# First group of a conditioned attention kernel: x1 made in transposed form, weights turned per output block, wv turned by VectorE and DMA

### What does this kernel compute?

```python
def layer0(x, idx, weights):                  # weights: 200 x 64 x 64
    return x + einsum('bct,bcd->bdt', x, weights[idx])

def layer1(x, cond, Wq, Wk, Wv, Wo):          # each 512 x 512
    q, k, v = (heads(einsum('bsd,ed->bse', x, W)) for W in (Wq, Wk, Wv))
    q = q * minimum(cond, 4.0)
    scores = where(causal, einsum('bhqd,bhkd->bhqk', q, k) / sqrt(32), lowest)
    out = einsum('bhqk,bhkd->bhqd', softmax(scores), v)
    return x + einsum('bsd,ed->bse', unheads(out), Wo)

out = layer1(layer0(x), cond, Wq, Wk, Wv, Wo)
```

### What was edited?

The first group's x1 is produced transposed directly by matmuls that hold x stationary and move the chosen weights (`first_x1T`); the untransposed x1 is made as well, later, by `first_layer(0)` after the first query block. A weight is now turned per block of output features, so that query block j needs only block j of wq; two blocks of wq are turned ahead of the first projection, the others between projections. wv is no longer turned by TensorE: VectorE turns its 32x32 blocks, 16 DMAs move them, and ScalarE and VectorE split the result. Loads are issued in another order and on other queues. The first group's orders of work change on every engine. The diff, cut to its core:

```diff
--- before.py
+++ after.py
...
-    PROLOGUE = "wq0 wq1 wq2 wq3 t0 t1 t2 t3".split()
-    FIRST = ("wk0 q0 wk1 q1 wk2 q2 wk3 q3 wv0 k0 wv1 k1 wv2 k2 wv3 k3 wo0 v0 wo1 v1 wo2 v2 v3 wo3").split()
+    PROLOGUE = "wq0 wq1".split()
+    FIRST = "q0 wq2 q1 wq3 q2 wk0 q3 wk1 k0 wk2 k1 wk3 k2 k3 v0 wo0 v1 wo1 v2 wo2 v3 wo3".split()
...
+        def load_one_w(engine, g, b, loaded):
+            a, h, m = b // 4, b // 2 % 2, b % 2
+            s = engine.value_load(idx[0:1, bass.ds(g * GB + b, 1)], min_val=0, max_val=NCOND - 1)
+            engine.dma_start(w_sb[h * HALF:(h + 1) * HALF, a, m, :],
+                             cond_w[bass.ds(s, 1)].rearrange("o c d -> (o c) d")).then_inc(loaded, 16)
...
             sp.dma_start(idx[:, :], idx_v).then_inc(idx_loaded, 16)
+            for a in range(2):
+                for h in range(2):
+                    sp.dma_start(x_sb[h * HALF:(h + 1) * HALF, a], x_v[0, h, :, a]).then_inc(x0_loaded, 16)
             sp.wait_ge(idx_loaded, 16)
-            load_w(0, range(0, GB, 2), w0_loaded)
-            for h in range(2):
-                sp.dma_start(x_sb[h * HALF:(h + 1) * HALF, 1], x_v[0, h, :, 1]).then_inc(x0_loaded[1], 16)
-            sp.wait_ge(w0_loaded[GB - 1], 16)
+            load_w(0, W0_SP, w0_loaded)
             sp.dma_start(raw["wk"], w_chunks["wk"]).then_inc(raw_loaded["wk"], 16)
...
             sp.dma_start(raw["wv"], w_chunks["wv"]).then_inc(raw_loaded["wv"], 16)
...
+                    load_w(g + 1, W1_SP if sec.first else range(2), [w_loaded] * GB)
+                if sec.first:
+                    move_wv()
+                else:
...
+            def load_wq(j):
+                act.dma_start(raw["wq"][:, j, :], w_chunks["wq"][:, j, :]).then_inc(wq_loaded[j], 16)
+
+            load_wq(0)
+            load_wq(1)
+            act.wait_ge(idx_loaded, 16)
+            for b in W0_ACT:
+                load_one_w(act, 0, b, w0_loaded[b])
+            load_wq(2)
+            load_wq(3)
...
+                copy(wT_h[k][:, :, j * P:(j + 1) * P],
+                     work[:, sec.bank(f), :].rearrange("q (c e) -> q c e", c=C)).then_inc(high_done, 1)
+
+            def x1T_high_0(c):
+                act.wait_ge(xT_full, c + 1)
+                copy(x1T_h[:, c, :].rearrange("q (a h e) -> q h a e", a=2, h=2), xT_banks(c)).then_inc(x1T_high, 1)
...
+            def wv_hi(c):
+                act.wait_ge(wv_moved, 16 * R * R)
+                copy(wT_h["wv"][:, c, :].rearrange("q (p i b) -> q i p b", p=PAIRS, b=B32),
+                     x1T[:, c, :].rearrange("q (i p b) -> q i p b", p=PAIRS, b=B32)).then_inc(wv_high, 1)
...
             def first_section(sec):
-                for j in range(C):
-                    weight_high(sec, "wk", j)
-                for c in range(3):
-                    weight_high(sec, "wv", c)
-                    k_copy(sec, c)
-                weight_high(sec, "wv", 3)
+                x1_copy(0, 0, 0)
+                x1_copy(0, 0, 1)
+                weight_high(sec, "wq", 2)
+                x1_copy(0, 0, 2)
+                x1_copy(0, 0, 3)
+                weight_high(sec, "wq", 3)
+                weight_high(sec, "wk", 0)
+                weight_high(sec, "wk", 1)
+                k_copy(sec, 0)
+                weight_high(sec, "wk", 2)
+                k_copy(sec, 1)
+                weight_high(sec, "wk", 3)
                 for p in range(PAIRS):
                     x1_copy(1, 1, p)
+                for c in range(C):
+                    wv_hi(c)
+                k_copy(sec, 2)
+                k_copy(sec, 3)
                 exp(0, 0)
-                k_copy(sec, 3)
+                v_copy(sec, 0)
+                weight_high(sec, "wo", 0)
                 exp(0, 1)
-                weight_high(sec, "wo", 0)
-                v_copy(sec, 0)
+                v_copy(sec, 1)
                 weight_high(sec, "wo", 1)
-                v_copy(sec, 1)
+                v_copy(sec, 2)
                 weight_high(sec, "wo", 2)
-                v_copy(sec, 2)
                 exp(0, 2)
                 v_copy(sec, 3)
                 x1T_hi(1, 0)
                 weight_high(sec, "wo", 3)
-                exp(0, 3)
                 for c in range(1, C):
                     x1T_hi(1, c)
+                exp(0, 3)
...
+                nc.vector.tensor_tensor(wT_l[k][:, :, j * P:(j + 1) * P],
+                                        work[:, sec.bank(f), :].rearrange("q (c e) -> q c e", c=C),
+                                        wT_h[k][:, :, j * P:(j + 1) * P].bitcast(F32), ALU.subtract
                                         ).then_inc(emptied[sec.bank(f)], 1)
...
+            def x1T_low_0(c):
+                dve.wait_ge(x1T_high, c + 1)
+                nc.vector.tensor_tensor(x1T_l[:, c, :].rearrange("q (a h e) -> q h a e", a=2, h=2), xT_banks(c),
+                                        x1T_h[:, c, :].bitcast(F32).rearrange("q (a h e) -> q h a e", a=2, h=2),
+                                        ALU.subtract).then_inc(x1T_low, 1)
...
+            def turn_wv(c):
+                if c == 0:
+                    dve.wait_ge(raw_loaded["wv"], 16)
+                nc.vector.transpose(turned_x1[:, :, c, :], raw["wv"][:, c, :].rearrange("q (j a) -> q j a", a=B32)
+                                    ).then_inc(wv_turned, 1)
+
+            def wv_lo(c):
+                dve.wait_ge(wv_high, c + 1)
+                nc.vector.tensor_tensor(wT_l["wv"][:, c, :].rearrange("q (p i b) -> q i p b", p=PAIRS, b=B32),
+                                        x1T[:, c, :].rearrange("q (i p b) -> q i p b", p=PAIRS, b=B32),
+                                        wT_h["wv"][:, c, :].bitcast(F32).rearrange("q (p i b) -> q i p b", p=PAIRS,
+                                                                                 b=B32),
+                                        ALU.subtract).then_inc(wv_low, 1)
...
             def first_section(sec):
+                q_scale(sec, 0)
+                weight_low(sec, "wq", 2)
+                q_scale(sec, 1)
+                weight_low(sec, "wq", 3)
+                turn_wv(0)
+                turn_wv(1)
+                q_scale(sec, 2)
+                weight_low(sec, "wk", 0)
+                turn_wv(2)
+                turn_wv(3)
+                q_scale(sec, 3)
+                weight_low(sec, "wk", 1)
+                weight_low(sec, "wk", 2)
+                weight_low(sec, "wk", 3)
+                add_eye(1)
                 for c in range(C):
-                    weight_low(sec, "wk", c)
-                    q_scale(sec, c)
-                weight_low(sec, "wv", 0)
-                add_eye(1)
-                weight_low(sec, "wv", 1)
-                weight_low(sec, "wv", 2)
+                    wv_lo(c)
+                for p in range(PAIRS):
+                    turn_x1(1, 1, p)
                 mask_scores(0, 0)
                 max_rows(0, 0)
                 mask_scores(0, 1)
-                weight_low(sec, "wv", 3)
                 max_rows(0, 1)
-                for p in range(PAIRS):
-                    turn_x1(1, 1, p)
                 sum_rows(0, 0)
                 weight_low(sec, "wo", 0)
                 sum_rows(0, 1)
                 weight_low(sec, "wo", 1)
                 mask_scores(0, 2)
                 max_rows(0, 2)
+                turn_prob(0, 0)
                 mask_scores(0, 3)
                 max_rows(0, 3)
-                turn_prob(0, 0)
+                turn_prob(0, 1)
                 weight_low(sec, "wo", 2)
-                turn_prob(0, 1)
-                sum_rows(0, 2)
                 x1T_lo(1, 0)
                 weight_low(sec, "wo", 3)
-                sum_rows(0, 3)
+                sum_rows(0, 2)
                 for c in range(1, C):
                     x1T_lo(1, c)
+                sum_rows(0, 3)
...
-                    last = nc.tensor.transpose(bank[:, c * P:(c + 1) * P], raw[k][:, c, j * P:(j + 1) * P], ident[:, :])
...
+            def first_x1T(c):
+
+                if c == 0:
+                    pe.wait_ge(w_ready, 1)
+                    pe.wait_ge(x0_loaded, 64)
+                if c == 3:
+
+                    pe.wait_ge(x1T_low, 1)
+                banks = av if c == 2 else score[:, c % 3 * 2:c % 3 * 2 + 2, :]
+                for a in range(2):
+                    for m in range(2):
+                        for h in range(2):
+                            last = nc.tensor.matmul(banks[:, h, (2 * a + m) * S:(2 * a + m + 1) * S],
+                                                    x_sb[h * HALF:(h + 1) * HALF, a, m, c * P:(c + 1) * P],
+                                                    w_sb[h * HALF:(h + 1) * HALF, a, m, :], start=True, stop=True)
+                last.then_inc(xT_full, 1)
...
             def first_layer(g):
 
...
                 if not (isinstance(g, int) and g == 0):
                     pe.wait_ge(x_loaded, g * 64)
-                    pe.wait_ge(masked, g * C - 2).then_inc(layering, 1)
```

(154 more changed lines are left out.)

10 lines of the change are left out of this document (removed).

### What did one profiled run look like?

The page is one execution under the profiler, slowest core; times in us unless marked ns, Lnnn a source line. Parts: engine busy times, 40 slices in busy tenths (PEclk is TensorE's granted clock), DMA queues, the critical chain, the costliest instruction groups (busy, mean ns, idle before and its releaser), DMA issues.

```text
span 464.6 us, 13709 instructions
## 1 busy us (share of the span) xinstructions
PE 443.6 (95%) x5860; PEld 352.1 (76%) x5860; DVE 280.8 (60%) x345; ACT 130.5 (28%) x209; POOL 129.3 (28%) x77
## 2 busy tenths in 40 slices
PE   7789988999999999999969999999999999999997
PEld 6467666878878788878858788887888788888885
DVE  2434788296646876297632877447763887447752
ACT  3412524142212340142301423114401324113310
POOL 3000543063302460054300543015510444006600
PEclk9999998999999999999979999999999999999999
DMA  7840135203460145303451024510434024300242
GB/s 192 285 92 1 32 75 136 47 1 86 121 162 11 32 117 152 78 4 70 136 149 28 1 67 117 164 31 23 115 123 115 6 61 123 95 3 1 63 122 91
DMA packets 39291, 38.66 MB, mean 83 GB/s; under 512 B 8962, under 2 KB 25410, under 8 KB 39234
## 3 DMA queue, kind: packets, MB, share of 16 engines
q1 hardware_dynamic: 36706, 36.16, 29.4%
q10 hardware_dynamic: 2400, 1.57, 1.3%
q0 software_dynamic: 128, 0.07, 0.1%
HBM read 13.66 MB, written 8.39 MB: 47 GB/s over the span
## 4 chain that ended last, share of the span: by engine, by line
PE 87%; DVE 4%; SPq 3%; issue 2%; DMA 2%; ACT 2%; DVEq 0%
PE work L685 55%; PE work L717 19%; PE score L742 5%; PE av L757 4%; PE score L665 3%; DVE prob L485 1%; DMA w_sb<-in_L_cond_weights_dram 1%; DVE rowmax L492 1%; SPq L187 1%; SPq L194 1%; SPq L195 1%; DVE QT L477 1%; DVE x1T_l L469 1%; DMA probT<-probT 0%; ACT x L317 0%
## 5 line engine op out<-in xcount | busy, mean ns | idle before, releaser
L288 POOL TENSOR_TENSOR prob<-prob,rowmax 128x1024 f32<-128x1024 f32 x32 | 61.6, 1926 | 268.5 <-DVE rowmax L492 268.5
L293 POOL TENSOR_TENSOR prob<-prob,rowinv 128x1024 f32<-128x1024 f32 x32 | 63.3, 1981 | 38.6 <-DVE rowinv L498 38.6
L685 PE MATMUL work<-x1T_h,wqT_l 128*128 128x512 f32 x128 | 53.5, 418 | 5.5 <-issue 4.1
L317 ACT ACTIVATE KT<-work 128x512 f32<-128x512 f32 x32 | 19.1, 598 | 133.4 <-PE work L685 133.4
L685 PE MATMUL work<-wvT_h,x1T_l 128*128 128x512 f32 x128 | 51.0, 399 | 2.0 <-DVE woT_l L436 1.4
L685 PE MATMUL work<-x1T_h,wkT_l 128*128 128x512 f32 x128 | 51.8, 404 | 0.7 <-DVE QT L477 0.4
L477 DVE TENSOR_TENSOR QT<-work,beta 128x512 f32<-128x512 f32 x32 | 22.1, 690 | 48.9 <-PE work L685 48.9
L485 DVE TENSOR_TENSOR prob<-score,mask 128x1024 f32<-128x1024 f32 x32 | 39.0, 1220 | 20.9 <-PE score L742 20.9
L685 PE MATMUL work<-x1T_l,wqT_h 128*128 128x512 f32 x128 | 51.3, 401 | 0.0
L685 PE MATMUL work<-x1T_h,wqT_h 128*128 128x512 f32 x128 | 51.1, 399 | 0.0
L685 PE MATMUL work<-wvT_l,x1T_h 128*128 128x512 f32 x128 | 50.1, 391 | 0.0
(11 more groups left out here) (69 smaller groups left out, 656.1 us busy)
## 6 DMA issues: line engine op xcount, KB each, us to landing
probT<-probT SPq DMA_DIRECT2D x64, 128.0 KB, 2.3
out_dram<-x SPq DMA_DIRECT2D x32, 256.0 KB, 2.0
x_sb<-in_x_dram SPq DMA_DIRECT2D x30, 256.0 KB, 4.1
x1T<-turned_x SPq DMA_DIRECT2D x112, 64.0 KB
prob<-in_L_cond_Wq_dram ACTq DMA_DIRECT2D x4, 256.0 KB, 3.9
prob<-in_L_cond_Wk_dram SPq DMA_DIRECT2D x1, 1024.0 KB, 5.3
x<-in_L_cond_Wv_dram SPq DMA_DIRECT2D x1, 1024.0 KB, 8.6
x<-in_L_cond_Wo_dram SPq DMA_DIRECT2D x1, 1024.0 KB, 11.2
```

What stands on the lines that cost most here:

```text
L288: nc.gpsimd.tensor_tensor(prob[:, c], prob[:, c], broadcast(rowmax, c), ALU.subtract).then_inc(shifted, 1)
L293: nc.gpsimd.tensor_tensor(prob[:, c], prob[:, c], broadcast(rowinv, c), ALU.mult).then_inc(normed, 1)
L317: return nc.scalar.activation(o, i, ACT.Copy)
L685: last = nc.tensor.matmul(bank, left[a](c), right[b](c), start=(n == 0), stop=(n == 3 * C - 1))
```

### What were the times without the change?

| | before |
|---|---|
| median of 3 runs | 467.13 us (466.7 to 467.54) |
| the profiled execution's own time | 466.32 us |
| its span | 464.6 us |
| TensorE (PE) busy | 443.6 us, 95% of the span |
| VectorE (DVE) busy | 280.8 us, 60% |
| ScalarE (ACT) busy | 130.5 us, 28% |
| GpSimd (POOL) busy | 129.3 us, 28% |
| mean granted TensorE clock | 0.989 of full speed |

### What happened to the run time?

New time over old: 1.0214, so slower.

The changed kernel takes 477.68 us in the median of 4 runs (475.81 to 478.47), the kernel before 467.34 us beside it: ratio 1.0214, 95% interval 1.0187 to 1.0241. It is 10.3 us slower; the prediction said 470, at most 473.5.

A forecast was written before the change was run, and what follows sets the result against it. TensorE was taken as nearly full once the first attend has begun, so its start sets the time: 15 + 27 + 33 = 75 us, 3 us later than 72.07, giving 470 us, range 465.8 to 473.5.

The forecast's parts named there:

- The direction: Whole kernel: slower, at 470 us; chances 0.64 slower, 0.12 the same, 0.24 faster.
- the middle: First query block's start to first attend: gets longer, 27 us to the second first layer's end, then 33 us.
- the start: Kernel's beginning: x1 made transposed and fewer loads ahead bring the first query block to 15 us, about 5 us gained.
- a stall of the second value block: Before the second value block: TensorE stands some 4.5 us, as ScalarE empties the first only behind the exponential.
- 27 and 33: Query block's start to second first layer's end, 27 us; from there to the first attend, about 33 us.

### Why was the prediction wrong?

**The direction and the middle were right; the start was mis-sized, and one cost was missing.** The changed kernel is 10.3 us slower (477.68 against 467.34) mainly because its first attend starts 7.5 us later (79.60 against 72.07 us). Two causes of about the same size make that delay, a low clock at the start (4.66 us) and the order of the first group (4.51 us). Behind the attend TensorE waits for its own instructions inside the steady loop, for 1.6 us more in the profiled run.

**The step that failed: the start, put at 15 us for the first query block, with TensorE's blocks behind it at the length they had.** The query block started at 19.0 us and took 5.06 us instead of 3.00. Two things were overlooked. The first layer's weights landed no earlier: SyncE issues three of them behind four loads of x, and the last of those three, issued at 7.83 us, is the last to land, at 11.80 us by the trace (before, the last landed at 11.69). That it was the order of the loads was not tried. So TensorE could start on the transposed x1 only at 12.55 us. And TensorE had run out of fillers, the idle-time matmuls that keep it busy, at 9.1 us; after 3.46 us of idle its granted clock stood at 0.50 until past 22 us, so that nearly all of the transposed x1 and of the first query block ran at 1.2 GHz. With 24 fillers instead of 10 the clock stayed at 1.00, transposed x1 took 3.7 us instead of 6.5, the query block 2.99, the attend came 4.66 us earlier (74.94 us), and the kernel took 473.94 us. The Trainium skill ("TensorE: Matmul & The Clock Gate", Part 1) calls the throttled state the default, which activity releases; the trace agrees, 0.50 after the idle against 1.00 with the fillers. The estimate of the start would have needed the question: what does TensorE do while it waits for the weights, and for how long?

**The order of the first group cost about what was forecast.** The prediction had the first scores stand behind both first layers, a wait of 1.8 us for the last block of wk and the identity added to the second group's weights (measured 1.79), VectorE busy with wv and turns of x1 ahead of the masks, a stall of the second value block (forecast 4.5, measured 2.12), and the attend 33 us after the end of the second first layer (measured 30.7). The chain of waits of the changed kernel goes through these operations in this order. wv's subtractions took 0.69 us each where 1.1 was put in. From the start of the query block to the end of the second first layer it put 27 us; it was 29.9, of which 2.1 is the query block at the low clock. That 27 and 33 add up to nearly the measured 60.6 us is thus partly luck; with the clock kept up it was 58.5. With the order put back from the first scores on, in a kernel whose start was already kept at full clock, the attend came 4.51 us earlier (70.43 against 74.94) and the time fell from 473.94 to 470.72 us. Put back alone, with the low clock at the start left as it was, the order gained nothing in time (477.64 us): a wait of 2.01 us for instructions appeared in the first scores, with a fallen clock behind it, and the attend came only 1.5 us earlier.

**So at the attend:** 4.66 us of low clock and 4.51 of order, less 1.64 that the rest of the change gains, are the 7.53 us of delay. This holds for the order in which the two were undone, and each figure is from one profile.

**What the prediction did not have at all: where the code lies.** It took the time behind the first attend as fixed. The change also moved TensorE's loop by 94 instructions, and the traces show packets of 16 KB on a DMA queue of kind "instruction". When 24 tiny matmuls (0.72 us) were put into TensorE's idle time in the kernel *before*, which moves its loop by 96 instructions, that kernel took 476.61 us instead of 467.79; waits of 1.8 us with no releaser appeared in both iterations within a matmul of the place where the changed kernel has its own of 1.6 us, and one of 2.37 us ahead of the loop, with half clock behind it. Part of these 8.8 us may be a colder start, which makes 2.0 us in the profiled run. And when the changed kernel with both repairs (fillers, and order of before) got 104 more instructions ahead of its loop, which then began 255 later than in the kernel before, the waits with no releaser behind the first attend fell from 7.3 to 4.9 us (4.1 in the kernel before) and the time from 470.72 to 467.84 us. The list of waits names no releaser, but the packets point to one: away from the jump back, all 18 such waits of over 0.2 us in the eight traces end 1.2 to 1.5 us after an instruction packet has landed. The Trainium skill ("Runtime: NRT & Kernel Launch", Instruction fetch mechanics) says that instructions are fetched ahead in blocks of 256, and that a taken branch can stall on the fetch. The trace agrees for the branch, with 4.0 to 5.7 us at the jump back to the loop's start in every profile; the page also calls the crossing of a block mostly hidden, and so it is here, with one wait away from the jump back for 48 packets in the changed kernel, but where many short matmuls follow one another a wait costs up to 2.4 us.

**What stays.** With all three undone (clock, order, code position) the change is worth nothing: 467.84 us, 1.0013 (0.9983 to 1.0043) of the kernel before. Its attend is then 1.84 us earlier, but TensorE waits 1.4 us for VectorE, which is behind with the second group's x1 and the sums, in the next group; of the lead 0.45 us is left at the second attend (85.94 against 86.39 us). How much of the changed kernel's own 10.3 us is code position beyond the 1.6 us in its profiled run, which was its fastest, was not measured: that kernel was not run with its code alone moved.

### What carries over to other kernels?

A start is priced by what TensorE does while it waits, and not only by the transfers ahead of it: fillers must last until the awaited load lands, and when a change moves that load or the first work, they are to be counted anew. When work is moved ahead of the first softmax, follow the chain through every engine's fixed order to the attend; this arithmetic held within about 2 us here. And some 100 more instructions ahead of a loop can cost several microseconds by themselves, so before a loss of 1 to 2% is put down to the schedule, look for waits without a releaser in dense stretches, compare their ends with the landings on the instruction queue, and try a shift of the code.

### What had not been expected of the hardware

Twenty-four fillers of 0.72 us in idle time made an otherwise unchanged kernel 1.84% slower (interval 1.42 to 2.27%); a colder start may have a part in it. Waits without a releaser (up to 2.4 us) stood within or shortly behind the stretches of 128 short matmuls, scores and attends, that TensorE runs through in 1.5 us, and ended 1.2 to 1.5 us after a 16 KB instruction packet had landed. Among these waits, the granted clock fell to 0.50 behind the one of 2.37 us and behind three of the four of 2.0 us, and stayed at 1.00 behind the fourth and behind those of 1.58 and 1.80 us.
